# GpSimd's indirect row stores: progress waits and landing waits taken out, eight stores per pair in the first attention

## The edit

In the first attention GpSimd no longer waits for TensorE's steps (`probs_tr`, `gv_done`, `y_done`) ahead of its row stores; it issues eight stores in each of the turns i = 2 to 7, where it issued four in turn 2 and seven in each later one, and `rstd2_of(i + 1)` still ends the turn. The 16 stores that are left follow, with no wait for the landing of earlier ones; before there were 25, with a landing wait after each group of four up to store 48. In the second MoE's routing the landing wait between the third and fourth store ahead of the last `rstd2_of`, and the one ahead of store 48, are gone. The waits inside `dispatch` (for `placed`, and for the landing of the pair before) stay.

```diff
-            def landed(l, k):
-
-                q, c, j = k // 8, k % 8 // 4, k % 4
-                n = PAIRS * l + q
-                if c:
-                    pool.wait_ge(S.slots1, 512 * l + 64 * q + 16 * (j + 1))
-                else:
-                    pool.wait_ge(slots2[n % 2], 64 * (n // 2) + 16 * (j + 1))
-
-            def bursts(l, first, upto, size):
-
-                for k in range(first, upto):
-                    dispatch(l, k)
-                    if (k - first) % size == size - 1 and k + 1 < upto:
-                        landed(l, k)
-
...
                 for i in range(2, PAIRS):
-                    n = 2 * i
-                    if i > 2:
-                        pool.wait_ge(S.probs_tr, n + 1)
-                        row()
-                        pool.wait_ge(S.gv_done, min(n + 3, SEQS))
-                        row()
-                    pool.wait_ge(S.y_done, n + 1)
-                    row()
-                    pool.wait_ge(S.probs_tr, n + 2)
-                    row()
-                    pool.wait_ge(S.gv_done, min(n + 4, SEQS))
-                    row()
-                    pool.wait_ge(S.y_done, n + 2)
-                    row()
-                    if i > 2:
+                    for _ in range(8):
                         row()
                     rstd2_of(i + 1)
-
-                bursts(0, k, 6 * 8, 4)
-                for k in range(6 * 8, 2 * NT):
-                    dispatch(0, k)
+                while k < 2 * NT:
+                    row()
...
             rstd2_of(2 * PAIRS - 1)
             causal(PAIRS - 1, 1, GRP - 2)
             causal(PAIRS - 1, 1, GRP - 1)
-            bursts(1, k + 1, k + 5, 3)
+            for k in range(k + 1, k + 5):
+                dispatch(1, k)
             rstd2_of(2 * PAIRS)
-            for k in range(k + 5, 6 * 8):
-                dispatch(1, k)
-            landed(1, 6 * 8 - 1)
-            for k in range(6 * 8, 2 * NT):
+            for k in range(k + 1, 2 * NT):
                 dispatch(1, k)
```

## What the kernel has to compute

```python
x = x + attn_a(layernorm(x))          # one head of 128, w_q w_k w_v w_o
x = x + ffn(layernorm(x))             # router, 8 experts, top 2, capacity 1280
x = x + attn_b(layernorm(x))          # 16 heads of 8, causal
x = x + ffn(layernorm(x))             # same weights as the first ffn

def ffn(x):
    combine, dispatch = top2_gating(x @ router_w, capacity)
    expert_in = einsum('nec,nh->ech', dispatch, x)
    hmid = silu(einsum('ech,ehf->ecf', expert_in, w1) + b1[:, None, :])
    expert_out = einsum('ecf,efh->ech', hmid, w2) + b2[:, None, :]
    y = einsum('nec,ech->nh', combine, expert_out)
    return y + 0.1 * (silu(x @ sw1 + sb1) @ sw2 + sb2)
```

## Where the time went without the edit

| quantity | before |
|---|---|
| time, median of 3 runs | 796.18 us (795.18 to 797.37) |
| span of the profiled execution | 793.4 us |
| TensorE (PE) busy | 722.6 us (91%) |
| VectorE (DVE) busy | 496.4 us (63%) |
| ScalarE (ACT) busy | 448.2 us (56%) |
| GpSimd (POOL) busy | 444.0 us (56%) |
| row stores to `x_slots`, L596 | 128, busy 131.3 us, mean 1025 ns |

### Profiler output for the unedited kernel

The page is one execution under the profiler, slowest core; times in us unless marked ns, Lnnn a source line. Parts: engine busy times, 40 slices in busy tenths (PEclk is TensorE's granted clock), DMA queues, the critical chain, the costliest instruction groups (busy, mean ns, idle before and its releaser), DMA issues.

```text
span 793.4 us, 18466 instructions
## 1 busy us (share of the span) xinstructions
PE 722.6 (91%) x6320; PEld 657.1 (83%) x6320; DVE 496.4 (63%) x1581; ACT 448.2 (56%) x1148; POOL 444.0 (56%) x564
## 2 busy tenths in 40 slices
PE   6888779699999998799999998999979999999997
PEld 5777679699999998577777776777759999999996
DVE  5877674244444446678888889877767445444436
ACT  3555354244444443587877878787745444446644
POOL 7367767155655571154544767777767255555550
PEclk9999999899999999799999999999999999999999
DMA  7898111233333322433432344223101233333219
GB/s 251 278 314 189 43 44 51 69 104 104 93 100 107 94 82 89 151 88 105 128 116 87 118 118 154 91 89 118 53 26 47 79 93 99 101 92 106 87 31 317
DMA packets 70437, 89.37 MB, mean 113 GB/s; under 512 B 13016, under 2 KB 54586, under 8 KB 70248
## 3 DMA queue, kind: packets, MB, share of 16 engines
q1 hardware_dynamic: 60144, 70.56, 29.6%
q0 software_dynamic: 9216, 17.34, 6.5%
q10 hardware_dynamic: 984, 0.29, 0.2%
HBM read 49.63 MB, written 39.67 MB: 113 GB/s over the span
## 4 chain that ended last, share of the span: by engine, by line
PE 58%; POOL 5%; DVE 5%; DMA 5%; issue 4%; SPq 4%; ACT 2%; POOLq 0%; DVEq 0%; ACTq 0%
PE bank L959 22%; PE bank L938 18%; PE bank L1044 4%; SPq L427 3%; DMA qc<-qk_rows 3%; PE bank L909 2%; POOL pt L697 2%; PE bank L1003 2%; POOL x_slots L596 2%; PE bank L1021 2%; PE bank L1025 2%; DVE negp L1937 2%; PE bank L999 1%; DVE x L1923 1%; PE bank L1004 1%
## 5 line engine op out<-in xcount | busy, mean ns | idle before, releaser
L1311 ACT ACTIVATE hT<-bank,bias_T 128x256 f32<-128x256 f32 x448 | 175.7, 475 | 199.7 <-PE bank L938 199.7
L627 POOL DMA_INDIRECT y_rows<-yo,row_cur x160 | 157.9, 987 | 143.2 <-DVE yo L1835 116.4
L596 POOL DMA_INDIRECT x_slots<-xr,slot_u x128 | 131.3, 1025 | 50.2 <-issue 32.0
L1937 DVE TENSOR_REDUCE negp<-bank 128x2 f32<-128x512 f32 (+1 forms) x192 | 129.5, 685 | 45.8 <-PE bank L1004 26.8
L959 PE MATMUL bank<-w_s,hT 128*128 128x128 f32 x1280 | 155.9, 275 | 0.0
L959 PEld LDWEIGHTS bank<-w_s,hT 128*128 128x128 f32 x1280 | 150.0, 192 | 0.0
L697 POOL TENSOR_SCALAR_AFFINE_SELECT pt<-pt 128x512 f32<-128x512 f32 x128 | 86.2, 681 | 91.4 <-ACT pt L1383 91.1
L938 PE MATMUL bank<-xT_hl,w_hl 128*128 128x256 f32 x960 | 135.0, 290 | 1.8 <-DVE xT_hl L1709 1.8
L1383 ACT ACTIVATE pt<-bank 128x512 f32<-128x512 f32 x192 | 107.8, 596 | 41.8 <-PE bank L1025 39.7
L1835 DVE TENSOR_TENSOR yo<-bank,b_b 128x256 f32<-128x256 f32 x80 | 34.0, 425 | 147.0 <-PE bank L959 147.0
L938 PEld LDWEIGHTS bank<-xT_hl,w_hl 128*128 128x128 f32 x960 | 120.4, 191 | 2.4 <-issue 2.4
(11 more groups left out here) (220 smaller groups left out, 1224.0 us busy)
## 6 DMA issues: line engine op xcount, KB each, us to landing
xg<-x_slots SPq DMA_DIRECT2D x80, 136.0 KB, 2.2
w_s<-in_L_ffn_w SPq DMA_DIRECT2D x32, 256.0 KB, 3.2
qk_rows<-qks SPq DMA_DIRECT2D x16, 512.0 KB, 4.1
bdk<-qk_rows SPq DMA_DIRECT2D x192, 32.0 KB
qc<-qk_rows SPq DMA_DIRECT2D x48, 128.0 KB, 2.9
x_slots<-xg SPq DMA_DIRECT2D x1, 5440.0 KB, 21.3
y_rows<-xg SPq DMA_DIRECT2D x1, 4096.0 KB, 16.4
yab<-y_rows SPq DMA_DIRECT2D x16, 256.0 KB, 3.4
```

The costliest lines, as they stand in the source:

```text
L596: pool.indirect_dma_start(x_slots, bass.IndirectOffsetOnAxis(ap=slot_u[:, c, t:t + 1], axis=0), xr[:, t, :], None, bounds_check=E * CAP - ...
L627: pool.indirect_dma_start(y_rows, bass.IndirectOffsetOnAxis(ap=row_cur[:, g % ROWS, j:j + 1], axis=0), yo[:, g % RING, j, :], None, bounds ...
L1311: a = act.activation(hT[:, w % 2, f, :], HB[2 * (w % 2) + f // 2][:, (f % 2) * 256:(f % 2) * 256 + 256], ACT.Silu, bias=bias_T[:, b0 + f:b ...
L1937: dve.tensor_reduce(dst, AB[(g + k) % 2][:, :].rearrange("p (j k) -> p j k", j=heads), AX.X, ALU.max, negate=True).then_inc(S.amax_done, 1)
```

## On the chip

New time over old: 1.0096, so slower.

The changed kernel takes 803.74 us (median of 12 runs, 801.17 to 809.10), the kernel before 796.80 us (12 runs, 793.01 to 803.24). The ratio is 1.0096, 95% interval 1.0074 to 1.0117: slower by about 1%. The profiled executions have spans of 801.3 and 793.4 us.

A forecast was written before the change was run, and what follows sets the result against it. The prediction took the first attention's pair chain, delayed by GpSimd's stores, and TensorE's idling for the last rows as bounds. First MoE +7.0 and second routing -1.6 gave +5.4 us, 801.6 us, range 796.5 to 806.

The forecast's parts named there:

- GpSimd being a full turn behind: First attention: after a rstd 3.3 us late, GpSimd waits for slot numbers finished only 1.6 us after the previous turn's rstd.
- A turn of 13.5 us: First attention: rstd 1.3, slot numbers 1.6, restart about 0.4 and stores 10.2 us make a turn 2.4 us longer than before.
- The start, 3.3 us: First attention, first turn: the eighth store ends at 51.4 us, so the rstd begins 3.3 us late.
- The last rstd 15 us late: First attention: five longer turns and the start delay the last rstd, last router transposes and shared pieces by 15 us.
- TensorE's idle time of 6.13 us and 2 us of slow matmuls given back: Ahead of the first MoE's chunks: rows land before shared pieces end, regaining 6.13 us idling and an estimated 2 us.
- Forecast were 7.0: First MoE: chunks begin 15 - 8 = 7 us later than before.
- The second routing, 1.6 us: Second routing: without the landing wait the last rstd starts 1.8 us sooner and TensorE's 1.58 us wait for transposes goes.
- The way to the other side: First attention: pair-chain slack absorbs GpSimd's lateness, gaining 6.1, 2 and 1.6 us, about 786.5 us; faster by over 0.3%: 0.14.

## Afterwards

### Why the prediction was right, and where its terms were off

The prediction was slower by 5.4 us, 801.6 us; measured were 803.74 us against 796.80, 6.9 us more, and a ratio of 1.0096 (1.0074 to 1.0117), which is 5.9 to 9.3 us slower. The direction and the sequence of waits held; the size was a little short.

**Main cause.** The first attention's pair chain runs GpSimd's rstd, VectorE's normed rows, TensorE's router transposes. The eight stores in front of each rstd are now one whole pair of sequences, and the first of them needs slot numbers that VectorE computes in alternation with rows that need the rstd just ahead of it. So GpSimd waits 2.35 us for slot numbers behind each rstd of turns 2 to 6, and the next rstd comes later by that wait. Turns of the loop went from 11.14 to 13.76 us, and the last rstd from 103.86 to 119.81 us. Two runs show that neither the missing pauses nor eight stores as such are the cause. With seven stores a turn (four in the first) and every pause still removed the kernel took 788.81 us, ratio 0.9914 (0.9882 to 0.9946). With eight in each turn but four in the first, so that a turn never begins on fresh slot numbers, it took 788.09 us, ratio 0.9894 (0.9849 to 0.9939), at 11.71 us a turn. Of the 2.6 us that a turn grew, then, the eighth store makes 0.6 and the wait 2.0. With the changed kernel's stores untouched and only VectorE's slot steps moved ahead of its normed rows, turns fell to 12.22 us and the kernel took 793.98 us, ratio 0.9982 (0.9958 to 1.0006). The forecast had the wait and its source right, but put it down to GpSimd being a full turn behind. By stores issued it is ahead, eight at the end of turn 2 instead of four; the runs show that it matters where in a pair of sequences a turn begins.

**A turn of 13.5 us** was forecast as 1.3 us of rstd, 1.6 us until the slot numbers are ready, 0.4 us to restart and 10.2 us of stores. It is 13.76 us. The restart was undersized: from the end of `slot_u` (53.88 us) to the next store (54.68 us) it takes 0.8 us. Over five turns the quarter microsecond makes 1.3 us.

**The start, 3.3 us,** held: from the rstd ahead of turn 2 to the next one it is 13.98 us after and 10.71 before. **The last rstd 15 us late** was 15.95 us in the traces, and 16.4 if both are counted from the rstd ahead of turn 2, as the changed kernel's execution began this stage 0.44 us sooner.

**TensorE's idle time of 6.13 us and 2 us of slow matmuls given back.** Both held, the second with 2.2 us. The shared pieces behind the late rstd now cover the landing of the last rows entirely, so the first chunk's transposes have no wait and the lag is 15.95 - 6.13 = 9.8 us (155.15 against 145.32 us). The first chunk's 12 matmuls took 1.67 us instead of 2.90, granted clock 1.00 instead of 0.50, and at the second chunk the lag is 7.7 us. Forecast were 7.0.

**The second routing, 1.6 us,** held within what can be measured: with that part of the change alone the kernel took 795.05 us, ratio 0.9975 (0.9951 to 0.9999), 2.0 us. The terms as the traces show them add up to 7.7 + 0.44 (the earlier begin of the stage) - 2.0 = 6.1 us, at the lower end of the measured 5.9 to 9.3 us. In the changed kernel's profile TensorE worked beside the second routing at a clock of 0.70 where the profile before has 1.00, which cost 3.9 us, and so the gain does not show in the span. The change does not start this low stretch: in the kernel with the second routing's part alone it begins at 576 to 578 us, 11 us ahead of the first store that the edit moves, after a wait of 2.40 us for GpSimd that left the clock at 1.00 in the kernel before. All six profiles with the changed second routing have such a stretch (where VectorE's order was changed it ended ahead of the shared matmuls) and the one profile of the kernel before has none; why that execution was spared stays open. Its mean clock was 0.983, against 0.967 to 0.981 in 29 other executions of the same kernel.

**The way to the other side** was that slack in the pair chain absorbs GpSimd's lateness, with about 786.5 us. That slack exists, but is smaller than eight stores and the wait: it was 1.13, 0.70 and 0.55 us of waiting for VectorE's statistics, in three of the turns. Where the turn stayed near it, with seven stores, the time was 788.81 us.

**Pauses.** Two suspicions that the change invites are answered as well. Waiting for landings had cost time: with the first attention's loop and its step waits kept and only the landing waits removed the kernel took 789.26 us, ratio 0.9922 (0.9887 to 0.9958), its last store of the first MoE at 136.11 us instead of 140.73. And the waits for TensorE's steps had cost nothing: removing them too, at seven stores a turn, gave 788.81 us. So the change holds a gain of 6 to 7 us in the landing waits of both routings, and the eight stores a turn, placed as they are, cost about twice that (803.74 against 788.81 us).

### What to carry to other kernels

A helper engine that has idle time still sits on the critical chain if one small instruction of each turn does. Before work is put in front of that instruction, compare the turn's issue time with the chain's period, here 11.65 us with eight stores, 1.28 less with seven, against a chain of 11.1. Then ask which data the added work needs: if it is made behind the very result that is being delayed, the delay is paid twice, and moving the same work by half a turn (four stores first) can be worth more than its amount: here the same eight stores took a turn of 11.71 us instead of 13.76. Waits for the landing of transfers that no consumer needs yet are worth removing where the last transfer ends the stage, as at the first MoE here. What such a wait costs where other work covers the landing was not measured by itself.

### What the runs showed of the hardware

Indirect row stores issued back to back, with no landing wait between them, did not slow down: 0.97 to 0.98 us for most, 1.0 to 1.4 for a few, with 0.30 us between them, in trains of 8, 16 and 25. The mean of all 128 was 1011 ns in the changed kernel and 1025 ns before:

```profile
L596 POOL DMA_INDIRECT x_slots<-xr,slot_u x128 | 129.4, 1011 | 55.9 <-issue 34.2
```

Each store moves 128 rows of 136 floats, about 70 KB.
A wait of TensorE's of one size does not always end in one clock: after 2.39 us of waiting for `pt` the kernel before kept 1.00, and after 2.40 us at the same place the kernel with only the second routing changed had 0.50 from 578 to 582 us.
